# Graph network with experts: W_in multiplied into the first layer's weights, slot tables of the experts in float16

### What is the reference?

```python
# 6250 nodes, 100000 edges, 256 channels, 3 layers, 6 experts, top 2
def gnn(x):
    h = x @ W_in + b_in
    for l in range(3):
        agg = segment_sum(h[src], dst) / deg
        h = relu(agg @ W_agg[l] + h @ W_self[l] + b_hid[l])
    return h @ W_out + b_out
x = x + gnn(layernorm(x))
f = layernorm(x)
# a router picks two experts a node; each expert is three 256x256 layers
x = x + sum_k routing[k] * expert_k(f)
```

### Which lines change?

The products W_in @ W_agg[0], W_in @ W_self[0], b_in @ W_agg[0] and b_in @ W_self[0] are made once on the chip, before the input layer. The bodies then multiply the transposed normalized rows by the fused weights, and hT_all keeps these rows in place of h. VectorE instead of ScalarE takes g out of PSUM and adds the fused bias. PE_COLS grows from 464 to 472. The experts' item tables are float16: an item's number is carried as the bit pattern 0x3C00 + n of a float16.

```diff
-PE_COLS = 464
+PE_COLS = 472
# GpSimd
-            pool.iota(item_no, [[P, ITEMS]], base=1, channel_multiplier=1, ...)
+            pool.iota(item_no.bitcast(I32), [[P, ITEMS]], base=CODE + 1, channel_multiplier=1)
+            pool.tensor_copy(item_h.bitcast(I16), item_no.bitcast(I32)).then_inc(e_consts, 1)
...
-                                       item_no[:, bass.ds((i * 2 + r) * EROW, EROW)].unsqueeze(2)
+                                       item_h[:, bass.ds((i * 2 + r) * EROW, EROW)].unsqueeze(2)
# item_lo, item_hi are now float16 views, half as wide in bytes
# ScalarE
+            act.copy(b_wide, bias_in[:, :].unsqueeze(2).to_broadcast([P, KC, P])).then_inc(b_widened, 1)
+            act.wait_ge(win_turned, 1)
+            act.copy(gath[:, FUSE0:FUSE0 + KC * C], banks[3][:, :]).then_inc(win_t_ready, 1)
+            act.wait_ge(products_fused, 1)
+            act.copy(wg[:, 0:KC * C], banks[4][:, :])
+            act.copy(ws[:, 0:KC * C], banks[5][:, :])
+            for k in range(KC):
+                act.activation(bias_hid[:, k:k + 1], banks[7][:, k:k + 1], ACT.Identity,
+                               bias=bias_hid[:, k:k + 1])
+            act.copy(g_bias, banks[6][:, 0:C]).then_inc(weights_fused, 1)
             # ... then the square root of the row variances, as before
...
             def input_layer(i):   # t_evac copies as before, then
-                act.wait_ge(h_kept, CREDIT + i)
-                for q, (a, z) in enumerate(PAIRS):
-                    act.wait_ge(m_done, i * NPAIR + (q + 1))
-                    for k in range(KC):
-                        ins = act.activation(hr4[:, a:z, k], by_tile(banks[M_BANK[q]], z - a)[:, :, k],
-                                             ACT.Identity, bias=bias_in[:, k:k + 1])
-                    ins.then_inc(m_evac, 1)
-                keep_h(i, i, m_evac)
+                go(act, t_evac, CREDIT + i * NPAIR + NPAIR)
+                act.copy(hT_all[:, bass.ds(i * (BODY * C), BODY * C)], xT_ring).then_inc(h_kept, 1)
...
                 normal_rows(i + 1)
-                evac_g(i)
# TensorE
+            pe.wait_ge(pos_kept, 2 * NT)
+            # 4 transposes of W_in, b_in @ W_agg[0], b_in @ W_self[0], then
+            for bank, w in ((4, wg), (5, ws)):
+                for k in range(KC):
+                    for m in range(KC):
+                        ins = pe.matmul(banks[bank][:, k * C:(k + 1) * C], win_t[:, m, k * P:(k + 1) * P],
+                                        w[:, m * C:(m + 1) * C], start=(m == 0), stop=(m == KC - 1))
+            ins.then_inc(products_fused, 1)
+            pe.wait_ge(weights_fused, 1)
             with pe.Fori(0, BODIES) as i:
                 transposes(i, IN_BANK)
-                # W_in products of the body, L1004
-                g_products(i, 0, m_evac)
+                g_products(i)      # reads xr4 and the fused wg
# VectorE, behind turns_counted and ahead of the first table columns
+            dve.wait_ge(weights_fused, 1)
+            with dve.Fori(0, BODIES) as i:
+                dve.wait_ge(g_free, CREDIT + i)
+                for q, (a, z) in enumerate(PAIRS):
+                    dve.wait_ge(g_done, NPAIR * i + (q + 1))
+                    nc.vector.tensor_tensor(g3[:, a:z], banks[G_BANK[q]][:, 0:(z - a) * C]...,
+                                            g_bias.unsqueeze(1).to_broadcast([P, z - a, C]), ALU.add)\
+                        .then_inc(g_evac, 1)
             dve.sem_inc(p_ready, 1)
...
-            link(nc.vector.tensor_scalar(item_i, banks[3][:, 0:ETILES], -1.0, None, ALU.add))
+            link(nc.vector.tensor_copy(item_code, banks[3][:, 0:ETILES]))
+            link(nc.vector.tensor_scalar(item_i, item_code.bitcast(I16), float(-CODE - 1), -1.0,
+                                         ALU.add, ALU.max))
```

More of the change, by code:

```diff
@@ L11 @@
 I32 = mybir.dt.int32
+I16 = mybir.dt.int16
 P = 128
@@ L20 @@
 TOP_K = 2
+CODE = 0x3C00
 EPS = 1e-5
@@ L180, in gnn_moe @@
                  for r in range(MASKS)]
-        mask_bits = [scratch[5 + r // 2].bitcast(mybir.dt.int16)[:, (r % 2) * COLS:(r % 2 + 1) * COLS]
+        mask_bits = [scratch[5 + r // 2].bitcast(I16)[:, (r % 2) * COLS:(r % 2 + 1) * COLS]
                      for r in range(MASKS)]
@@ L191, in gnn_moe @@
         part_b = tables[:, COLS:2 * COLS]
+        FUSE0 = 2 * BODY * C - 2 * C - KC * P
+        win_t = gath[:, FUSE0:FUSE0 + KC * C].rearrange("p (m c) -> p m c", m=KC)
+        b_wide = gath[:, FUSE0 + KC * C:FUSE0 + KC * C + KC * P].rearrange("p (m c) -> p m c", m=KC)
+        assert 3 * COLS + HCOLS <= FUSE0 and 2 * BODY * C - FUSE0 == KC * C + KC * P
+        g_bias = onehot[:, 0:C]
         iota_h = gath[:, 2 * BODY * C:2 * BODY * C + IW // 2].bitcast(F16)
@@ L259, in gnn_moe @@
         fT, h1T, h2T = ([room(KC * P) for _ in range(2)] for _ in range(3))
-        item_lo, item_hi = ([acc[:, (2 * w + r) * EROW * P:(2 * w + r) * EROW * P + EROW * width]
-                             .rearrange("p (b c) -> p b c", b=EROW) for r in range(2)]
+        item_lo, item_hi = ([acc[:, (2 * w + r) * EROW * P:(2 * w + r) * EROW * P + EROW * width // 2]
+                             .bitcast(F16).rearrange("p (b c) -> p b c", b=EROW) for r in range(2)]
                             for w, width in enumerate((P, ETILES)))
@@ L266, in gnn_moe @@
         item_no, eslot_lo, eslot_hi = (room(ITEMS) for _ in range(3))
+        item_h = room(ITEMS // 2).bitcast(F16)
+        item_code = room(ETILES // 2).bitcast(F16)
         eslot_i, etemp_i = (room(ITEMS).bitcast(I32) for _ in range(2))
@@ L347, in gnn_moe @@
         t_evac = sem("t_evac")
-        m_done = sem("m_done")
-        m_evac = sem("m_evac")
+        b_widened = sem("b_widened")
+        win_turned = sem("win_turned")
+        win_t_ready = sem("win_t_ready")
+        products_fused = sem("products_fused")
+        weights_fused = sem("weights_fused")
         g_done = sem("g_done")
@@ L426, in gnn_moe @@
                     g_free, self_done, lg_done, g_evac,
-                    m_evac, self_evac, rh_ready, lg_evac, first_added, body_done)
+                    self_evac, rh_ready, lg_evac, first_added, body_done)
         N_CONSTS = 10
@@ L645, in _ @@
             pool.memset(e_ones, 1.0).then_inc(e_consts, 1)
-            pool.iota(item_no, [[P, ITEMS]], base=1, channel_multiplier=1,
-                      allow_small_or_imprecise_dtypes=True).then_inc(e_consts, 1)
+            pool.iota(item_no.bitcast(I32), [[P, ITEMS]], base=CODE + 1, channel_multiplier=1)\
+                .then_inc(e_consts, 1)
             pool.iota(pad_i, [[P, ETILES]], base=ROWS, channel_multiplier=1).then_inc(e_consts, 1)
             pool.wait_ge(e_consts, 3)
+            pool.tensor_copy(item_h.bitcast(I16), item_no.bitcast(I32)).then_inc(e_consts, 1)
             pool.affine_select(out=e_lower, in_=e_ones, compare_op=ALU.is_gt, fill=0.0,
@@ L654, in _ @@
                                channel_multiplier=-1).then_inc(e_consts, 1)
+            pool.wait_ge(e_consts, 6)
             with pool.Fori(0, ITEMS // EROW // 2) as i:
@@ L731, in _ @@
                     .then_inc(counts_copied, 1)
+            act.wait_ge(weights_in, 16 * (2 + 2 * LAYERS + 2))
+            act.copy(b_wide, bias_in[:, :].unsqueeze(2).to_broadcast([P, KC, P])).then_inc(b_widened, 1)
[8 more added lines that the diff above has]
+            act.copy(g_bias, banks[6][:, 0:C]).then_inc(weights_fused, 1)
             act.wait_ge(consts, N_CONSTS)
@@ L735, in _ @@
                 .then_inc(std_ready, 1)
-            act.wait_ge(weights_in, 16 * (2 + 2 * LAYERS + 2))
-            def evac_g(n):
-                act.wait_ge(g_free, CREDIT + n)
-                for q, (a, z) in enumerate(PAIRS):
[L742 to L752, removed]
             act.wait_ge(stats_ready, 1)
@@ L780, in _ @@
                 normal_rows(i + 1)
-                evac_g(i)
             input_layer(BODIES - 1)
-            evac_g(BODIES - 1)
             act.wait_ge(p_ready, 1)
@@ L972, in transposes, with g_products @@
                     ins.then_inc(t_done, 1)
-            def g_products(n, w, ready):
+            def g_products(n):
                 for q, (a, z) in enumerate(PAIRS):
-                    pe.wait_ge(ready, CREDIT + n * NPAIR + (q + 1))
+                    pe.wait_ge(t_evac, CREDIT + n * NPAIR + (q + 1))
                     pe.wait_ge(g_evac, CREDIT + n * NPAIR + (1 if q == 3 else 0))
@@ L982, in g_products @@
                             ins = pe.matmul(banks[G_BANK[q]][:, (t - a) * C:(t - a + 1) * C],
-                                            hr4[:, t, k], wg[:, bass.ds(w * (KC * C) + k * C, C)],
+                                            xr4[:, t, k], wg[:, k * C:(k + 1) * C],
                                             start=(k == 0), stop=(k == KC - 1))
@@ L993, in _ @@
             pe.wait_ge(weights_in, 16 * (2 + 2 * LAYERS + 2))
+            pe.wait_ge(pos_kept, 2 * NT)
+            for m in range(KC):
+                for k in range(KC):
```

(30 more changed lines are left out.)

### Where does the old version spend its time?

The page is one execution under the profiler, slowest core; times in us unless marked ns, Lnnn a source line. Parts: engine busy times, 40 slices in busy tenths (PEclk is TensorE's granted clock), DMA queues, the critical chain, the costliest instruction groups (busy, mean ns, idle before and its releaser), DMA issues.

```text
span 4059.2 us, 99294 instructions
## 1 busy us (share of the span) xinstructions
PE 3117.4 (77%) x12136; PEld 1923.2 (47%) x12137; DVE 2514.0 (62%) x6413; ACT 679.6 (17%) x1408; POOL 2785.8 (69%) x2944
## 2 busy tenths in 40 slices
PE   6699987777777877777777777677777777768993
PEld 3665544434444443444444444344444444448993
DVE  9259976555555555555555555566666556656666
ACT  0589960000000000000000000000000000023551
POOL 0777747777777776777777777677777777616672
PEclk9899988888888788888778788788888888878997
DMA  3110013333333333333333333333333333331226
GB/s 96 37 28 0 1 47 112 112 112 112 112 112 112 112 112 100 112 112 113 112 112 112 112 112 112 99 112 113 110 111 112 111 111 110 94 119 55 91 91 222
DMA packets 206122, 404.53 MB, mean 100 GB/s; under 512 B 59408, under 2 KB 123664, under 8 KB 205904
## 3 DMA queue, kind: packets, MB, share of 16 engines
q0 software_dynamic: 132832, 335.11, 28.9%
q1 hardware_dynamic: 66688, 60.89, 4.6%
q10 hardware_dynamic: 6384, 6.42, 0.5%
HBM read 355.91 MB, written 46.31 MB: 99 GB/s over the span
## 4 chain that ended last, share of the span: by engine, by line
DMA 34%; PE 26%; issue 13%; DVE 8%; ACTq 7%; POOL 5%; DVEq 4%; ACT 2%; SPq 1%; POOLq 0%
DMA gath<-g_rows,tables 32%; PE bank L1115 7%; PE bank L1028 6%; ACTq L841 5%; POOL gath L637 5%; PE bank L1234 5%; DVE acc L1596 2%; PE bank L1245 2%; DVEq L1586 2%; DVE selfp L1341 1%; PE bank L1004 1%; PE bank L1125 1%; DMA hT_all<-expert_rows 1%; PE bank L1088 1%; ACT gath L757 1%
## 5 line engine op out<-in xcount | busy, mean ns | idle before, releaser
L637 POOL DMA_INDIRECT gath<-g_rows,tables x2346 | 2223.4, 948 | 744.5 <-ACTq L844 557.3
L1115 PE MATMUL bank<-gath,onehot 128*128 x4998 | 1930.7, 498 | 727.2 <-SPq L498 381.5
L1115 PEld LDWEIGHTS bank<-gath,onehot 128*128 128x128 f32 x4998 | 953.0, 227 | 1597.6 <-issue 1564.2
L1596 DVE TENSOR_TENSOR acc<-acc,bank 128x257 f32 x2499 | 1050.4, 420 | 659.4 <-PE bank L1115 463.1
L1508 DVE TENSOR_TENSOR onehot<-bank,tables 128x1152 f32<-128x1152 f32 (+1 forms) x294 | 379.3, 1291 | 494.5 <-PE bank L1115 357.5
L831 ACT COPY misc<-hT_all 128x256 f32 x147 | 59.4, 404 | 2891.2 <-PE bank L1115 2153.2
L623 POOL DMA_INDIRECT records<-selfp x320 | 317.7, 993 | 197.9 <-issue 100.5
L1028 PE MATMUL bank<-selfp 128*128 128x512 f16 x1856 | 310.5, 328 | 1.2 <-ACT selfp L800 0.8
L1028 PEld LDWEIGHTS bank<-selfp 128*128 128x128 f16 x1856 | 176.3, 97 | 135.0 <-ACT selfp L800 13.3
L800 ACT ACTIVATE selfp<-selfp,tables 128x128 f16<-128x128 f16 x464 | 222.4, 479 | 1.5 <-PE bank L1028 1.5
L1234 PE MATMUL bank<-acc 128*128 128x128 f32 x1664 | 205.5, 277 | 0.1
(11 more groups left out here) (284 smaller groups left out, 1983.9 us busy)
## 6 DMA issues: line engine op xcount, KB each, us to landing
gath<-g_rows,tables POOLq DMA_INDIRECT x2346
g_rows<-wg SPq DMA_DIRECT2D x98, 128.0 KB
hT_all<-expert_rows SPq DMA_DIRECT2D x14, 896.0 KB, 11.6
acc<-in_x SPq DMA_DIRECT2D x7, 896.0 KB, 11.2
g_rows<-gath SPq DMA_DIRECT2D x7, 896.0 KB
wg<-in_x SPq DMA_DIRECT2D x49, 128.0 KB
features<-gath SPq DMA_DIRECT2D x7, 896.0 KB, 4.1
out_rows<-selfp ACTq DMA_DIRECT2D x7, 896.0 KB, 9.1
```

What stands on the lines that cost most here:

```text
L637: pool.indirect_dma_start(gath3[:, j % RING, 0:C], None, g_dram[l % 2], bass.IndirectOffsetOnAxis(ap=slot_src[:, j:j + 1], axis=0))\
L1115: pe.matmul(banks[bank_of(b)][:, 0:AW], onehot3[:, b], gath[:, bass.ds(place, AW)], start=True, stop=True).then_inc(summed, 1)
L1596: nc.vector.tensor_tensor(acc[:, row], acc[:, row], banks[bank_of(b)][:, 0:AW], ALU.add)\
```

### How long did it take before?

| | before |
|---|---|
| median of three runs | 4059.57 us |
| the profiled execution: its own time, and the span of its profile | 4061.7 us, 4059.2 us |
| mean granted TensorE clock | 0.846 |
| busy: PE, DVE, ACT, POOL | 77%, 62%, 17%, 69% |
| chain that ended last, shares of the span: DMA gath<-g_rows; table products (L1028) | 32%; 6% |
| on the chain: first W_in products start; table products start | 130.2 us; 243.8 us |
| on the chain: ACT starts to clear acc, behind the last table column | 556.3 us |

### What did the forecast say?

The chain of waits was taken to run through the input layer, paced by TensorE, and the experts' slot tables, with the gather layers unchanged: 4059.6 - 42 - 15 = 4002 us, between 3988 and 4022.

### Faster or slower?

The changed kernel takes 4021.3 us (median of 4 runs, 4019.09 to 4023.5) against 4061.58 us: a ratio of 0.99, 95% interval [0.9883, 0.9917], so 40.3 us less. The profiled execution took 4019.44 us with a span of 4017.7 us. The forecast was 4002 us between 3988 and 4022: the direction holds, the range holds by 0.7 us (two of the four runs, 4023.16 and 4023.5 us, lie above it), and the gain was given 17 us too large.

The account below looks back on a forecast made before the run.

Parts of the forecast that it names:

- 9 us a body, by a loop through the store of g: Input layer: the g store (some 7 us, an estimate) and the evictions behind it form a loop of about 9 us.
- forecast 49 us sooner: Input layer: 7 us less in each of seven bodies, 49 us, with the table products following directly.
- fusing the weights costs nothing: Input layer: fusing the weights falls into the wait for the row statistics and costs nothing.
- The scattered part ends near 514 us, about with TensorE, and 42 us are left: Edge tables: scatters end near 514 us, about with TensorE; 42 us of the input layer's 49 are left.
- 15 us in the experts' slot tables: Experts' slot tables: products under 1 us, VectorE or GpSimd sets about 4.6 us for two steps: 15 us over seven pairs.
- The gather layers stay as they are: The three gather layers between input layer and slot tables stay as they are.
- gather layers 2% longer: Most plausible slower case: gather layers, with a moving TensorE clock, take 2% (60 us) longer: 4062 us; slower 0.02.

### Why the direction was right and the sum 17 us too large

**The main cause.** The change took W_in's products out of a chain of TensorE work that every later stage waits for. A body of the input layer needed 16.0 us and now needs 8.1, and the edge table's products start 52.8 us sooner. With W_in put back into the bodies, and all else of the change kept, a body takes 14.3 us and the kernel 4059.06 us, 0.9995 [0.9985, 1.0004] of the time before: without it the rest of the change gives nothing that can be measured. The other 9.8 of the 52.8 us come from taking the evictions of g off ScalarE; with W_in left in the bodies 2.8 of them reached the gather layers.

**9 us a body, by a loop through the store of g.** This was pessimistic. The store was taken to hold its buffer for 7 us, which no run shows: VectorE waited for it at most 4.6 us a body, and TensorE went on meanwhile. In the same body VectorE also waited 1.2 us for TensorE's products, so the loop through the store has room to spare. TensorE sets the 8.1 us, its 6.2 us of products and 1.9 us of transposes. The start of the table products was forecast 49 us sooner and is 52.8. That fusing the weights costs nothing was right: they were written by 107.0 us, and ScalarE then waited 15.6 us for the row variances.

**The scattered part ends near 514 us, about with TensorE, and 42 us are left.** The last scatter starts at 514.2 us and has landed at 516.3, and the gather layers' first add comes 43.2 us sooner. TensorE's last table product starts at 511.6 us, but the scatters end the stage all the same, since their records must be read back and decoded. With eight more columns scattered instead of multiplied, TensorE was done 5.1 us sooner and the kernel took 12.2 us more (4033.5 us). Of the 9.6 us between 52.8 and 43.2, the table products take 7.5 themselves: 320.7 us from first to last start instead of 313.2, and 315.1 without the eight more columns. The other 2.1 pass between the last of them and the first add. With the columns left as before, the scatters would have let the first add come only 32.9 us sooner (552.7 us).

**15 us in the experts' slot tables.** This is the step that failed. The forecast took VectorE's and GpSimd's durations as work that overlaps, so that the slower engine, at 4.6 us for two steps, would set the pace once the products were short. The products did become short, 38.9 to 11.0 us busy, but two steps take 6.07 us and the stage became only 3.1 us shorter, 44.5 to 41.4. GpSimd's multiply and VectorE's 728-wide one-hot hardly overlap: the one-hot takes 0.92 us alone and 2.1 us when it is issued during a multiply, ending some 0.8 us behind it. With the multiply moved to ScalarE it took 0.92 us in every step, and the stage 34.7 us. With the tables put back to float32 the kernel took 4020.58 us: this half of the change is worth nothing that the times can show. Its stage then took 43.1 us, so float16 is shown to make 1.7 of the 3.1 us. The same float32 stage took 44.5 us before at a mean granted TensorE clock of 0.62, with products of 385 ns in the mean; the 43.1 us come with 0.81 and 324 ns (both lie between the two levels, 1.2 and 2.4 GHz). That the clock makes the other 1.4 us fits these rows but was not isolated.

The sign was in the rows before: a mean of 1235 ns for 728 elements beside 1081 ns for 896 of the same operation. That the wider one was the faster was the sign that the narrower one is held at times: before the change single ones took from 0.92 to 2.1 us, as the view of their source line has it (both widths, the 896-wide ones at 1.08 us; min, median, max in ns):

```profile
L1724 DVE TENSOR_TENSOR acc<-iota_f,acc x28: 916/1079/2117, 3636.6 to 3680.0; 128x728 f32<-128x728 f32 x14, 128x896 f32<-128x896 f32 x14
```

The Trainium skill, "SBUF — State Buffer", section "SBUF: two separate sides", says that GpSimd and a VectorE instruction with two SBUF inputs share one pair of ports, which whichever starts first keeps for its whole instruction. By that rule the one-hot runs after the multiply, and this case's traces agree: 2.1 us beside GpSimd, 0.92 us beside ScalarE.

**The gather layers stay as they are.** Here 6.9 of the 43.2 us gained ahead of them were missing behind them: from first to last add they took 2966.6 us before and 2973.5 after. The view of the adds' source line gives the first and the last start, before, in the changed kernel, and in the one whose only difference, the float32 tables, comes after these layers:

```profile
L1596 DVE TENSOR_TENSOR acc<-acc,bank x2499: 402/422/426, 585.6 to 3552.2; 128x257 f32 x193
```

```profile
L1617 DVE TENSOR_TENSOR acc<-acc,bank x2499: 401/423/426, 542.4 to 3515.9; 128x257 f32 x193
```

```profile
L1613 DVE TENSOR_TENSOR acc<-acc,bank x2499: 403/422/426, 542.0 to 3508.5; 128x257 f32 x193
```

The same instructions take 2973.5 us in the changed kernel and 2966.5 with the float32 tables. With W_in kept in the bodies they take 2972.8 us, with 464 instead of 472 columns on TensorE 2973.9, and with the items' numbers multiplied on ScalarE 2966.1. A spread between executions would fit, as the whole time of one kernel spreads by up to 11.4 us, but each kernel was profiled once. The three long ones are the three kernels that multiply in float16 on GpSimd, a stage behind these layers; whether that is chance was not tried, and the cause of the 7 us stays open. The opposite case of the forecast, gather layers 2% longer, did not come.

**The balance.** In the profiled executions: 52.8 us in the input layer, less 7.5 in the table products and 2.1 between them and the first add, less 6.9 in the gather layers, and with 3.1 from the slot tables and 2.1 around them, 41.5 us of span. Against the forecast the slot tables are 12 us short and the gather layers 7, which was partly made up elsewhere.

### What carries over to other kernels?

Fuse a product of weights into the next weights where the data pass through TensorE on the chain, and look at once for the parallel path that then ends the stage: here the scatters would have left 32.9 us of the gain instead of 43.2, had eight columns not been moved from GpSimd to TensorE. Before the durations of VectorE and GpSimd are taken as overlapping, compare the same instruction at different times: if it is slow only beside the other engine, count it behind that engine's instruction and not beside it (here 2.07 + 0.96 = 3.03 us a step). A third engine, even with seven instructions for one, can then be the faster place.

### What did the runs show of the hardware?

- A scatter of one column to HBM is issued every 1.26 us (0.96 busy, 0.30 between) during the input layer and about every 1.34 us during the table products (1020 ns busy in the mean, 200 to 500 us). What slows it there was not isolated.
- Seven scaled copies of 104 columns took ScalarE about 0.37 us each (35.8 us for 98; single ones last 457 ns in the mean and overlap), and still beat GpSimd's one multiply of 728 columns in this loop.
